# Order and counting of the plane stores, place of the carried division, and first slot of each engine's loop

### Which function is being tuned?

```python
x = L0_attn_x                                   # (16, 1024, 256)
xn = _layernorm(x)
# attention: rotary Q and K, causal softmax, output projection
Q, K, V = xn @ Wq.T + bq, xn @ Wk.T + bk, xn @ Wv.T + bv
Q, K = _rope(Q, pos), _rope(K, pos)             # split into 16 heads of 16
scores = where(causal, (Q @ K.T) / sqrt(16), -1e9)
attn = softmax(scores) @ V
a = concat(attn) @ Wo.T + bo
# feed-forward: squared relu, then spikes counted over five steps
h = square(relu(xn @ W_fc.T))                   # 1024 wide
y = h @ W_proj.T
for _ in range(5):
    reset = mem > 1
    mem = 0.9 * mem + y - reset
    spikes += mem > 1
return x + a + spikes / 5
```

### Which lines change?

`store_planes` issues the low plane's store ahead of the high plane's. The low planes' stores count on semaphores of their own (`lows_out`), and each consumer waits for the one whose buffer it writes: the relus 1 and 3 and the rotation's second half for `lows_out`, the high plane's copy for `planes_out`, and the ring's loads for both. VectorE's carried division goes from place (3, 0), where it stood ahead of the first rotation, to place (3, 1), behind it. The five engines' loops are told to begin at slot 0 of an instruction fetch block. Left out below are the opening's and the final's waits, which are split in the same way, and three of the five loops.

```diff
-INVERT_LAST, DIVIDE_LAST, INVERT_AT, DIVIDE_AT = (1, 3), (3, 0), (11, 0), (14, 0)
+INVERT_LAST, DIVIDE_LAST, INVERT_AT, DIVIDE_AT = (1, 3), (3, 1), (11, 0), (14, 0)
...
         planes_out = [sem("planes_out0"), sem("planes_out1")]
+        lows_out = [sem("lows_out0"), sem("lows_out1")]
...
                 sp.dma_start(qk_dram[0, u % 2, lo, :, :, u // 2 * G:(u // 2 + 1) * G].rearrange("e p s -> p e s"), src
-                             ).then_inc(first_out[u] if u < 2 else planes_out[u % 2], 16)
+                             ).then_inc(first_out[u] if u < 2 else (lows_out if lo else planes_out)[u % 2], 16)
 
             def store_planes(nb, d, u):
                 g, is_k = u // 2, u % 2
                 alone(sp, plane_hi, nb * 4 + u + 1)
                 alone(sp, plane_lo, nb * 4 + u + 1)
-                for lo, src in enumerate((planes[u % 2][:, :, :].bitcast(F32), rot_b[u % 2][:, :, :])):
+                for lo, src, out in ((1, rot_b[u % 2][:, :, :], lows_out),
+                                     (0, planes[u % 2][:, :, :].bitcast(F32), planes_out)):
                     sp.dma_start(qk_dram[d, is_k, lo, :, :, g * G:(g + 1) * G].rearrange("e p s -> p e s"), src
-                                 ).then_inc(planes_out[u % 2], 16)
+                                 ).then_inc(out[u % 2], 16)
 
             def ring(d, quad, landed):
                 slot, tiles = quad % 2, slice(2 * quad, 2 * quad + 2)
...
                     if more and n == 14:
-                        for s in planes_out:
-                            alone(sp, s, (nb + 1) * 4 * 16)
+                        for s in planes_out + lows_out:
+                            alone(sp, s, (nb + 1) * 2 * 16)
...
-            with nc.Fori(1, B - 2, engines=bass.OrderedEngineSet([sp.engine]), hint_back_edge=True) as b:
+            with nc.Fori(1, B - 2, engines=bass.OrderedEngineSet([sp.engine]), hint_back_edge=True,
+                         head_slot={sp.engine: 0}) as b:
                 interval(b, True, True, True, True)
...
                 act.wait_ge(rot_sum, nb * 4 + u + 1)
                 if u >= 2:
-                    act.wait_ge(planes_out[u % 2], (nb * 2 + 1) * 2 * 16)
+                    act.wait_ge(planes_out[u % 2], (nb * 2 + 1) * 16)
                 act.activation(planes[u % 2][:, :, :], rot[u % 2][:, :, :], ACT.Copy).then_inc(plane_hi, 1)
 
...
                 elif i == 1:
-                    act.wait_ge(planes_out[0], (nb * 2 + 2) * 2 * 16)
+                    act.wait_ge(lows_out[0], (nb * 2 + 2) * 16)
                 elif i == 2:
                     act.wait_ge(plane_lo, nb * 4 + 4)
                     act.wait_ge(sq_done, nb * 4 + 4)
                 elif i == 3:
-                    act.wait_ge(planes_out[1], (nb * 2 + 2) * 2 * 16)
+                    act.wait_ge(lows_out[1], (nb * 2 + 2) * 16)
                 else:
...
 
-                        dve.wait_ge(planes_out[u % 2], (nb * 2 + 1) * 2 * 16)
+                        dve.wait_ge(lows_out[u % 2], (nb * 2 + 1) * 16)
                     dve.scalar_tensor_tensor(part_b[:, 0, :], bank, neg_bias, sin, ALU.subtract, ALU.mult, reverse0=True)
                     dve.scalar_tensor_tensor(part_b[:, 1, :], bank, bias, cos, ALU.add, ALU.mult).then_inc(rot_done, 1)
...
-            with nc.Fori(1, B - 2, engines=bass.OrderedEngineSet([pe.engine]), hint_back_edge=True) as b:
+            with nc.Fori(1, B - 2, engines=bass.OrderedEngineSet([pe.engine]), hint_back_edge=True,
+                         head_slot={pe.engine: 0}) as b:
                 interval(b, True, True, True, True)
```

More of the change, by code:

```diff
@@ L568, in opening @@
                     alone(sp, first_out[u], 2 * 16)
-                    sp.sem_inc(planes_out[u], 2 * 16)
-                for s in planes_out:
-                    alone(sp, s, 4 * 16)
+                    sp.sem_inc(planes_out[u], 16)
+                    sp.sem_inc(lows_out[u], 16)
+                for s in planes_out + lows_out:
+                    alone(sp, s, 2 * 16)
                 sp.wait_ge(cleared, 4)
@@ L622, in interval @@
                     if final and n == 13:
-                        for s in planes_out:
-                            alone(sp, s, B * 4 * 16)
+                        for s in planes_out + lows_out:
+                            alone(sp, s, B * 2 * 16)
                         sp.dma_start(spread_sb[:, :, :], spread).then_inc(spread_in, 16)
@@ L821, in _ @@
             interval(0, True, False, True, True)
-            with nc.Fori(1, B - 2, engines=bass.OrderedEngineSet([pool.engine]), hint_back_edge=True) as b:
+            with nc.Fori(1, B - 2, engines=bass.OrderedEngineSet([pool.engine]), hint_back_edge=True,
+                         head_slot={pool.engine: 0}) as b:
                 interval(b, True, True, True, True)
@@ L962, in opening @@
                     first_rectify(i)
-                for s in planes_out:
-                    act.wait_ge(s, 4 * 16)
+                for s in planes_out + lows_out:
+                    act.wait_ge(s, 2 * 16)
                 act.wait_ge(cleared, 4)
@@ L1004, in _ @@
             interval(0, True, False, True, True)
-            with nc.Fori(1, B - 2, engines=bass.OrderedEngineSet([act.engine]), hint_back_edge=True) as b:
+            with nc.Fori(1, B - 2, engines=bass.OrderedEngineSet([act.engine]), hint_back_edge=True,
+                         head_slot={act.engine: 0}) as b:
                 interval(b, True, True, True, True)
@@ L1389, in _ @@
             interval(0, True, False, True, True)
-            with nc.Fori(1, B - 2, engines=bass.OrderedEngineSet([dve.engine]), hint_back_edge=True) as b:
+            with nc.Fori(1, B - 2, engines=bass.OrderedEngineSet([dve.engine]), hint_back_edge=True,
+                         head_slot={dve.engine: 0}) as b:
                 interval(b, True, True, True, True)
```

### What does the profiler show before the change?

One profiled execution on the slowest core, in us unless ns is written; L12 is line 12 of the kernel. 1 busy time (PEld: TensorE's weight loads), 2 busy tenths in 40 slices (PEclk: granted clock), 3 DMA queues, 4 the chain that ended last, 5 costly groups with the idle time before them and its releaser, 6 DMA issues.

```text
span 2134.5 us, 67721 instructions
## 1 busy us (share of the span) xinstructions
PE 2092.1 (98%) x25532; PEld 1509.3 (71%) x25532; DVE 1384.5 (65%) x2136; ACT 1447.1 (68%) x1683; POOL 1108.9 (52%) x1070
## 2 busy tenths in 40 slices
PE   7999999999999999999999999999999999999998
PEld 6677776777767677676776767777677776767765
DVE  9566675756757566585665856667576675756644
ACT  4766767676676767767666676676767667676675
POOL 5564563635546455463644636456364554635533
PEclk9999999999999999999999999999999999999999
DMA  7444536455364553635535354453645536445343
GB/s 237 128 131 121 178 91 180 121 137 173 92 190 112 140 168 90 200 108 147 157 94 185 104 165 138 122 180 88 180 120 140 171 92 190 114 127 176 91 127 111
DMA packets 169731, 299.69 MB, mean 140 GB/s; under 512 B 25096, under 2 KB 114888, under 8 KB 157064
## 3 DMA queue, kind: packets, MB, share of 16 engines
q1 hardware_dynamic: 169224, 294.89, 47.7%
q10 hardware_dynamic: 256, 0.92, 0.2%
HBM read 174.63 MB, written 103.25 MB: 130 GB/s over the span
## 4 chain that ended last, share of the span: by engine, by line
PE 77%; DMA 7%; DVE 4%; issue 4%; ACT 4%; SPq 3%; POOL 1%; ACTq 0%; DVEq 0%; POOLq 0%
PE pair L1726 21%; PE pair L1497 16%; PE pair L1506 14%; PE pair L1709 12%; PE pair L1467 7%; PE pair L1415 4%; ACT probs L900 3%; DMA qk_dram<-rot_b 3%; PE pair L1489 3%; DMA recip_rows<-recip_dram 2%; SPq L474 2%; PE pair L1433 1%; DVE rot_b L1131 1%; DMA acc_dram<-rs 1%; DVE h_sq L1211 1%
## 5 line engine op out<-in xcount | busy, mean ns | idle before, releaser
L900 ACT ACTIVATE probs<-pair 128x1024 f32<-128x1024 f32 x1152 | 1141.0, 1028 | 507.0 <-PE pair L1709 503.2
L765 POOL TENSOR_TENSOR h_lo<-h_sq,h_hi 128x512 fp32r<-128x512 f32 x256 | 409.1, 1598 | 442.3 <-DVE h_hi L1213 440.5
L1506 PE MATMUL pair<-wproj_hi,h_hi 64*128 64x256 f32 x2048 | 589.6, 288 | 0.0
L1506 PE MATMUL pair<-wproj_hi,h_lo 64*128 64x256 f32 x2048 | 572.9, 280 | 0.0
L1506 PE MATMUL pair<-wproj_lo,h_hi 64*128 64x256 f32 x2048 | 572.0, 279 | 0.0
L773 POOL TENSOR_SCALAR_AFFINE_SELECT probs<-probs 128x512 f32<-128x512 f32 x512 | 380.1, 760 | 357.1 <-ACT probs L900 357.1
L1497 PE MATMUL pair<-xT_hi,wfc_hi 64*128 64x256 f32 x2048 | 548.3, 288 | 7.3 <-DVE fin L1160 2.5
L1726 PE MATMUL pair<-probs,v_sb 128*17 128x512 f32 (+3 forms) x6144 | 545.9, 488 | 0.9 <-ACT probs L900 0.9
L1497 PE MATMUL pair<-xT_lo,wfc_hi 64*128 64x256 f32 x2048 | 533.3, 279 | 0.0
L1497 PE MATMUL pair<-xT_hi,wfc_lo 64*128 64x256 f32 x2048 | 532.7, 279 | 0.0
L1709 PE MATMUL pair<-q_ring,k_ring 64*128 64x512 f32 (+3 forms) x3072 | 442.5, 355 | 11.7 <-ACT probs L900 4.4
(11 more groups left out here) (128 smaller groups left out, 2912.6 us busy)
## 6 DMA issues: line engine op xcount, KB each, us to landing
q_ring<-qk_dram SPq DMA_DIRECT2D x384, 128.0 KB
k_ring<-qk_dram SPq DMA_DIRECT2D x378, 128.0 KB
qk_dram<-planes SPq DMA_DIRECT2D x62, 512.0 KB, 2.8
qk_dram<-rot_b SPq DMA_DIRECT2D x62, 512.0 KB, 3.7
xn<-in_x SPq DMA_DIRECT2D x16, 1024.0 KB, 5.6
rs<-in_x SPq DMA_DIRECT2D x64, 256.0 KB, 2.8
acc_dram<-rs SPq DMA_DIRECT2D x64, 256.0 KB, 2.3
fin<-acc_dram SPq DMA_DIRECT2D x64, 256.0 KB, 4.7
```

The costliest lines, as they stand in the source:

```text
L765: pool.tensor_tensor(h_lo[i % HB][:, :], h_sq[i % HB][:, :], h_hi[i % HB][:, :].bitcast(F32), ALU.subtract).then_inc(h_lo_done, 1)
L900: act.activation(probs[BUFFER[n]][:, 2 * pr:2 * pr + 2, :], pair[m % NSLOT][:, :, :], ACT.Exp, scale=SCALE).then_inc(exp_done, 1)
L1506: return pe.matmul(proj_bank[:, t * D:(t + 1) * D], h[rows, a * T2 + t * P:a * T2 + (t + 1) * P], w[rows, f, :], start=i % ITEMS_OF_GROUP ...
```

### What were the times without the change?

| | before |
|---|---|
| median of 3 runs | 2136.64 us (2131.15 to 2138.54) |
| profiled execution: own time, span | 2136.28 us, 2134.5 us |
| TensorE busy, matmuls | 2092.1 us, 98% |
| VectorE busy | 1384.5 us, 65% |
| ScalarE busy | 1447.1 us, 68% |
| GpSimd busy | 1108.9 us, 52% |
| high plane's store, issue to landing (median) | 2.8 us |
| low plane's store, issue to landing (median) | 3.7 us |

### Did it help?

The edit hardly moved the run time (-0.26%).

| | before | after |
|---|---|---|
| median of 22 runs each | 2136.94 us (2131.15 to 2140.82) | 2131.82 us (2128.51 to 2133.04) |
| ratio, with its 95% interval | | 0.9974 (0.9968 to 0.9980) |
| profiled execution, span | 2134.5 us | 2130.3 us |
| TensorE busy | 2092.1 us | 2090.8 us |
| high plane's store, issue to landing | 2.8 us | 3.7 us |

The kernel became faster by 5.1 us, a quarter of a per cent, and its runs lie closer together: 4.5 us apart instead of 9.7 us.

What follows compares the result with a forecast made beforehand. The prediction took TensorE to bound the kernel, with only its idle time to win. Division 5 us plus stores 2 us, 7 us off 2136.6, gave 2129.6, predicted as 2130 us, between 2123 and 2138.

Steps and rivals of the forecast that it cites:

- What bounds the kernel: TensorE, over a whole batch: only its idle time, 0.7 to 1.4 us a batch, near 16 us over fifteen, can be won.
- The division: VectorE's carried division, moved behind the first rotation: nearly all of TensorE's 5.5 us rotation wait comes back, 5 us.
- The stores: Low plane's store first, counted alone: some 6 us of ScalarE's 14.1 us wait go, 2 us off the time.
- The loops' first slot: The five loops' start at slot 0: counted as nothing, as 0.7 us idle a batch leaves little for a turn.
- The sum, 2130 us: Whole kernel: 5 + 2 = 7 us off 2136.6 gives 2129.6, predicted as 2130 us.
- The likeliest outcome: Whole kernel: faster by over 0.3%, chance 0.50; within 0.3% had 0.42, slower 0.08.
- The strongest way to the other side: Accumulated rows' load lands late, holding the sync engine's queue: a microsecond or so in each of 15 batches, 2145 us; slower 0.08.

### Why was the prediction right, and which of its terms were not?

**Main cause.** The kernel is 5.1 us faster (ratio 0.9974, 0.9968 to 0.9980) because VectorE no longer makes TensorE wait for the carried division. With the division alone moved behind the first rotation the ratio was 0.9956 (0.9942 to 0.9970), 9.4 us. The stores alone gave 0.9982 (0.9973 to 0.9991), 3.9 us. TensorE's loop at slot 0 took about half of it back: with only that slot left out of the changed kernel the ratio was 0.9944 (0.9931 to 0.9957), 12 us faster than before and 6.4 us (3.4 to 9.4) better than with it.

**What bounds the kernel: right.** The prediction said that only TensorE's idle time, 0.7 to 1.4 us a batch, could be won. Without TensorE's slot the loop's thirteen batches all take 129.72 to 129.80 us, where they had taken 129.79 to 131.17 us: what was won is the spread above the shortest batch, and nothing below it. But not all of the idle time could be won: in the same two stretches of 130 us TensorE still idles for 0.6 to 0.8 us when every batch is at its shortest.

**The division, "nearly all of it back: 5 us": right mechanism, mis-sized.** It gave 9.4 us (6.4 to 12.4) by the runs and 6.4 us by the profiles' spans. The term was read from TensorE's wait for the rotation (5.5 us), and two things are wrong with that reading. Of the 5.5 us 2.2 lie in batch 0, where no division is carried; they stayed, and only 3.3 us could go. And the row holds only gaps wider than what the modelled ends of the matmuls cover: a batch whose rotation started 0.8 us late showed a wait of 0.53 us, and one 0.25 us late showed none. The better reading is how late the rotation starts in the batch, counted from its first value product: 22.0 us in where nothing holds it, 22.85 us in the sampled one. Over batches 1 to 14 of the profile before, the starts later than 22.0 us add to 5.9 us, and to 0.5 us with the division alone moved.

**The stores, "I count 2 us": right mechanism, a little small.** 3.9 us (1.9 to 5.8), with ScalarE's wait for the low plane's store down from 14.1 to 3.2 us and TensorE's for the exponentials from 4.4 to 3.1 us. The forecast had some 6 us of ScalarE's wait go, and 10.9 us went; as forecast, TensorE felt only a part of it. The high planes now land 0.9 us later, and behind the opening no wait for them shows.

**The loops' first slot, "I count nothing": this step failed.** It was argued that 0.7 us of idle time in a whole batch leaves little for a turn of the loop to give. That bounds a gain and says nothing of a loss. With TensorE's loop head at slot 0, its closing branch took 1302 ns (median) instead of 387 ns. The queued products cover part of that, and 8 of the loop's 12 turns show 0.16 to 0.56 us of idle TensorE. With the slots of the other four engines alone the ratio was 0.9998 (0.9989 to 1.0007), and between 250 and 1870 us their loops fetched no instructions.

What the long branch waits for stands in the traces. The last 16 KB packet of instructions before a turn started only 0.8 to 1.5 us ahead of the branch in the three kernels with TensorE's slot, and at all their 36 turns the branch ended 1.3 to 1.5 us behind that packet's landing. In the five kernels without the slot (60 turns) it started 1.9 to 4.9 us ahead and had landed before the branch began, and the branch took 0.35 to 0.49 us. So the long branch is a wait for that packet, which starts too close to it. Why it does so there isn't shown: one slot was measured, and moving the head also moves the branch and every block border in between. The Trainium skill, "Runtime: NRT & Kernel Launch", section "Instruction fetch mechanics", says that a taken branch whose target is outside the two blocks held forces a fetch of the target before execution goes on. The trace agrees in that a packet moves at every turn and the long branch ends only behind its landing; but in the kernel before the branch is taken as well, and there the packet is early enough to cost next to nothing.

**The same slot costs nothing in the kernel before.** There, alone, it gave 0.9999 (0.9990 to 1.0008), with the branch just as slow (1337 ns). So the stall costs time only once division and stores are out of the way; that much the ratios show. A likely reading is that in the old order the stall stands ahead of waits which shrink when TensorE comes later, and that behind the change it has none to hide behind. The rows bear out little of it. The exponentials' wait fell from 4.4 to 3.2 us; the rotation's fell from 5.5 to 4.3 us, but it was 4.2 us as well in a profile with the other four slots and a fast branch. Where the rest goes stays open.

**The sum, 2130 us: right by offsetting errors.** Division and stores were 6 us too small together (7 against 13.3 by their own runs; 12 with both and no slot on TensorE), and the slot's 6.4 us was missing. The two nearly cancel, so the nearness of 2130 to the measured 2131.82 us is luck in part. The likeliest outcome was given as faster by over 0.3%; the measured 0.26% (0.20 to 0.32) lies in the next one, within 0.3%.

**The strongest way to the other side** was that the accumulated rows, whose load goes out only behind the division, would land late. They did not: VectorE's addition waits for TensorE's output 34.5 us in both profiles, in no case for the load, which lands in 3.7 us after instead of 4.7 us.

### What carries over to other kernels?

A wait that is uneven from batch to batch is better sized by how late the delayed work starts in each batch than by the idle time at the bound engine: here 5.9 us of late starts against 3.3 us of waits that went, for a gain of 6.4 us between the profiles. Where an engine is 98% busy, look at its own instruction stream too: print the closing branch's duration and the last instruction packet ahead of it, before and after anything that moves a loop's code, and place each engine's loop by itself. And measure such a placement on the kernel in which it is to stay: the same slot cost nothing that could be measured while the waits were there, and 6.4 us once they were gone.

### What did the runs show of the hardware?

The carried division reads two SBUF operands on VectorE, and now runs beside GpSimd's sum of the first rotation. That sum took 3.3 us in the 14 batches with a division beside it, against 2.4 us for the 48 others. GpSimd's timeline after:

```profile
858.39 3.30 POOL L760 TENSOR_TENSOR rot<-rot,rot_b 128x1024 f32<-128x1024 f32 x1 [2.99 <-DVE rot_b L1117]
865.80 2.41 POOL L760 TENSOR_TENSOR rot<-rot,rot_b 128x1024 f32<-128x1024 f32 x1 [4.11 <-DVE rot_b L1117]
```

The division ran from 858.22 to 859.43 us, so it overlapped the sum by 1.04 us, and the sum became 0.9 us longer. The Trainium skill, "SBUF — State Buffer", section "Who interferes with whom", says that a VectorE instruction with two SBUF inputs contends with a GpSimd one that reads SBUF, and that the order of issue decides which of them blocks. The trace agrees: the sum, which began second, grew by near the whole overlap. ScalarE waited 5.8 us in 14 cases for the sum, but every batch of the loop took at most 129.80 us where TensorE's slot was left out, so nothing of it shows in the time.

The kernel before has the other order in its sampled batch. GpSimd masked exponentials up to 857.61 us:

```profile
856.38 1.23 POOL L773 TENSOR_SCALAR_AFFINE_SELECT probs<-probs 128x512 f32<-128x512 f32 x2 [1.55 <-ACT probs L900]
```

The division began inside that, at 857.04 us, and took 1.65 us instead of 1.21 us. In this one batch it was the division that was held, and the rotation behind it too.

TensorE's granted clock fell from 2.4 to 1.2 GHz for 3.4 us at a time (once 6.8 us, with TensorE's slot alone), at different places of different executions. In the profile before it did so at 55 us, just behind 2.4 us in which TensorE was idle, and the stretch's mean is 0.95; in the one after TensorE was idle for 2.5 us at the same place and the clock stayed (same columns as the windows above):

```profile
26.00:60.00 34.00, 29.37 (x375) 25.39 (x374) 32.47 (x54) 16.49 (x22) 24.52 (x19) 0.95 0.76 228
```

```profile
26.00:60.00 34.00, 29.39 (x398) 25.38 (x398) 32.49 (x54) 17.64 (x24) 24.52 (x19) 1.00 0.76 226
```

The kernel after had its dip at 2026 us instead, behind idle times of 0.83 and 0.42 us. Half the clock for 3.4 us is worth up to 1.7 us, nearly half of the stores' part, so spans of single profiles can't settle differences of that size and the ratios of many runs must.
